# A mixture-of-experts block whose tokens are bucketed by pair of experts instead of by expert

## The chip, the cores and the metric

The kernel runs on one core of a Trainium2 chip. The metric is device microseconds (us) of one execution. The engines are TensorE (PE, with its weight loads listed as PEld), VectorE (DVE), ScalarE (ACT), GpSimd (POOL) and SyncE (SP); SP issues the plain and the transposing DMAs here, POOL the indirect ones.

## The reference, cut to what matters

The block has 32 sequences of 256 tokens, 128 wide: 8192 tokens, 64 tiles of 128. The first half is a linear attention, the second half a feed-forward layer of 8 experts with 512 hidden units each, of which every token uses two.

```
h = layernorm(x) * (1 + ca) + sa
x = x + ga * attention(h)
h = layernorm(x) * (1 + cb) + sb
gate = softmax(h @ w_gate.T);  scores, idx = top_k(gate, 2)
for the two experts e of a token:  y_e = gelu(h @ W1[e] + b1[e]) @ W2[e] + b2[e]
x = x + gb * (scores[0] * y_idx0 + scores[1] * y_idx1)
```

The reference computes every expert for every token; the kernel only those that a token has chosen, by sorting token rows in DRAM.

## The kernel before, in words

**Attention stage.** The 16 pairs of sequences (4 tiles each) go through a software pipeline. `steps` (line 230) is called by PE, ACT and DVE with their own step function; each runs steps -1 to 3 written out, two hardware loops of 2 and 3 turns with two steps each, and steps 14 to 17 written out. The step leaves the attention result in `X`, the gate logits in `LGT`, and, with the second layernorm applied, the token rows in `ROW`: each row is 256 f16 numbers, a high and a low part of 128 (512 bytes).

**Routing.** Tiles form three groups of 24, 24 and 16 (`GPAIRS`, line 23). After the last step of a group, `route` runs: DVE (lines 823 to 884) picks the two experts of each token, PE counts with two matmuls (lines 1102, 1103), DVE turns the counts into one DRAM row for each of the two copies of a token (`POS`), packed by expert, and into the list of experts (`EXPT`). All engines take up the next step behind it.

**Scatter.** POOL (line 477) then sends each tile's rows to the group's DRAM buffer `slot_rows` twice, once for each expert: 2 indirect DMAs of 128 rows a tile, 128 in all. SP has zeroed that buffer during the attention stage (line 363).

**Feed-forward stage.** Each group's buffer is cut into slots of 256 rows of one expert. Space for rounding up gives 31 + 31 + 23 = 85 slots (`ST`, line 33). `ffn_loop` (line 247) goes through them, eight to a turn. For a slot, SP loads 256 rows with one transposing DMA (line 345), PE multiplies 12 times by the first weights (line 1115), ACT applies GELU (line 637), DVE splits the result in two f16 parts (lines 942, 944), PE multiplies 24 times by the second weights (line 1127), DVE adds the bias (line 953), and SP stores the 256 rows of the outcome (line 353). The ring has four slots: the load of slot t waits until PE is done with the first weights of slot t-4, and behind it in SP's queue stands the store of slot t-8 (`ring`, line 355). Each engine reads the slot's expert from `EXPT` into a register (line 261), four at a time.

**Gather and mix.** When all slots of a group are stored, POOL gathers the two outcomes of its tokens with two indirect DMAs a tile (line 494), 128 in all, four tiles (a chunk) at a time into a ring of eight chunks. DVE mixes a chunk with four instructions (lines 963 to 975), of which one stands behind every second slot of `ffn_loop` from turn `MIX0` on, and the rest behind the last slot. SP sends the finished chunk out (line 402). So gathers and mixing of the first two groups run beside the slots of the later ones.

Of the kernel before, what the change touches and what calls it, by code (L numbers as in the profile page):

```python
# [6 lines left out]
def build_adaln_block(nc, A):  # L7
# [3 lines left out]
    ds = bass.ds  # L11
# [11 lines left out]
    GPAIRS = (6, 6, 4)  # L23
# [6 lines left out]

    SLOT, SH = 2 * TOK, 2
    RING = 4
    ST = tuple(2 * TOK * n // SLOT + E - 1 for n in GT)
    S0 = tuple(sum(ST[:g]) for g in range(GROUPS + 1))
    SLOTS = S0[-1]
# [3 lines left out]
    JT = 2 * TOK * GTM // 2 // SLOT  # L39
# [8 lines left out]
    ZERO0 = tuple(sum(-(-s // ZS) for s in ST[:g]) for g in range(GROUPS + 1))  # L48
    MIX0 = S0[1] // BODY + 3
# [3 lines left out]
    with ctx:  # L53
# [69 lines left out]
        RT = sb("RT", [128, 12, GTM * E], f32)  # L123
        RS = sb("RS", [128, 12, GTM], f32)
        RC16 = sb("RC16", [128, GTM * E], f16)
        CW = sb("CW", [128, 2, TILES], f32)
        POS = sb("POS", [128, 2 * TILES], u32)
        EXPT = sb("EXPT", [128, SLOTS], i32)
        slot_ends = sb("slot_ends", [128, 3, E], f32)
        CMP = sb("CMP", [128, max(ST) * E], f32)  # L130
        iotaf = sb("iotaf", [128, 512], f32)
        iota_e = sb("iota_e", [128, GTM * E], f32)
        iota_j = sb("iota_j", [128, E * JT], f32)
        iota_s = sb("iota_s", [128, max(ST) * E], f32)
        notfirst = sb("notfirst", [128, E * TILES], f32)
# [14 lines left out]
        zero = sb("zero", [128, 2 * D], f16)  # L150
# [17 lines left out]
        xg = [nc.dram_tensor(f"slot_rows{g}", [ST[g] * SLOT, 2 * D], f16).ap() for g in range(GROUPS)]  # L168
        yg = [nc.dram_tensor(f"slot_out{g}", [ST[g] * SLOT, D], f32).ap() for g in range(GROUPS)]
# [8 lines left out]
        zero_ready, zeroed = sem("zero_ready"), [sem(f"zeroed{g}") for g in range(GROUPS)]  # L178
# [24 lines left out]
        scattered = [sem(f"scattered{g}") for g in range(GROUPS)]  # L203
# [43 lines left out]
        def ffn_loop(eng, stages, mix=None):  # L247
# [15 lines left out]
            def turn(n, steps=BODY, mix=None):  # L263
                static = isinstance(n, int)
                for k in range(steps):
# [9 lines left out]
                    if mix and k % 2:  # L275
                        mix(n - MIX0, n - MIX0, k // 2)

            fetch(0, 0)
            turn(0)
            if mix:  # L280
                with eng.Fori(1, MIX0) as n:
                    turn(n)
                with eng.Fori(MIX0, TURNS) as n:
                    turn(n, mix=mix)
            else:
                with eng.Fori(1, TURNS) as n:
                    turn(n)
# [20 lines left out]
        def _(sp):  # L308
# [25 lines left out]
            xgu = [t.rearrange("(n p) d -> n p d", p=SLOT) for t in xg]  # L334
            ygu = [t.rearrange("(n t p) d -> n p t d", p=128, t=SH) for t in yg]

            def load(g, n, k):

                t = RING * n + k
                if isinstance(n, int):  # L340
                    g = bisect(S0, t) - 1
                    if t == S0[g]:
                        sp.wait_ge(scattered[g], 16 * 2 * GT[g])
# [3 lines left out]
            def store(g, n, k):  # L347

                t = RING * n + k
                if isinstance(n, int):  # L350
                    g = bisect(S0, t) - 1
# [3 lines left out]
            def ring(n, g=None, h=None):  # L355

                for k in range(RING):
                    if not isinstance(n, int) or RING * n + k < SLOTS:
                        load(g, n, k)
                    if not isinstance(n, int) or LAG <= RING * n + k < SLOTS + LAG:  # L360
                        store(h, n - LAG // RING, k)

            def clear(n):

                for g, a in enumerate(ZERO0[1:]):
                    if ZERO0[g] <= n < a:
                        s = (n - ZERO0[g]) * ZS
                        rows = xg[g][s * SLOT:min(s + ZS, ST[g]) * SLOT, :].rearrange("(t p) d -> p t d", p=128)
                        sp.dma_start(rows, zero[:].rearrange("p (o d) -> p o d", o=1).broadcast_to([128, rows.shape[1], 2 * D])
                                     ).then_inc(zeroed[g], 16)  # L370

            sp.wait_ge(zero_ready, 1)
            for p in range(LOOPED, PAIRS):
                sp.wait_ge(fold_ready, p - EARLY + 1)
                if p > LOOPED + 1:
# [5 lines left out]
            ring(0)  # L381
# [4 lines left out]
            n = LAG // RING  # L386
            cuts = sorted(S0[1:] + tuple(s + LAG for s in S0[1:-1]))
            for cut in cuts:
                if cut // RING - n > 1:
                    with sp.Fori(n, cut // RING) as m:  # L390
                        ring(m, bisect(S0, RING * n) - 1, bisect(S0, RING * n - LAG) - 1)
                    n = cut // RING
                while n <= cut // RING:
                    ring(n)
                    n += 1
            while RING * n < SLOTS + LAG:
                ring(n)
                n += 1
# [5 lines left out]
            for k in range(RING):  # L404
                sp.wait_ge(y_out[k], 16 * stored(k, SLOTS))

        @block.gpsimd
        def _(pool):
# [18 lines left out]
            lists = ((iota_e, GTM * E, [[0, GTM], [1, E]]), (iota_j, E * JT, [[0, E], [SLOT, JT]]),  # L427
                     (iota_s, max(ST) * E, [[1, max(ST)], [0, E]]))
            for n, (t, size, pattern) in enumerate(lists):
                if n:  # L430
                    pool.wait_ge(iota_done, 3 + 2 * n)
                nc.gpsimd.iota(io[:, 0:size], pattern=pattern, base=0, channel_multiplier=0).then_inc(iota_done, 1)
                pool.wait_ge(iota_done, 4 + 2 * n)
                nc.gpsimd.tensor_copy(t[:], io[:, 0:size]).then_inc(iota_done, 1)
            nc.gpsimd.affine_select(out=upper[:], in_=upper[:], compare_op=ALU.is_gt, fill=0.0, base=0,
                                    pattern=[[1, 128]], channel_multiplier=-1).then_inc(route_const, 1)
            for g in range(GROUPS):
                nf = notfirst[:, E * G0[g]:E * (G0[g] + GT[g])].rearrange("p (e t) -> p e t", t=GT[g])
                nc.gpsimd.affine_select(out=nf, in_=nf, compare_op=ALU.is_gt, fill=0.0, base=0,
                                        pattern=[[0, E], [1, GT[g]]], channel_multiplier=0).then_inc(route_const, 1)  # L440
# [36 lines left out]
            def scatter(g):  # L477
                pool.wait_ge(zeroed[g], 16 * (ZERO0[g + 1] - ZERO0[g]))
# [8 lines left out]
            def gather(c, g):  # L487
# [3 lines left out]
                for k in range(2):  # L491
                    for t in range(CH):
                        o, i = ((c % YRING) * 2 * CH + k * CH + t) * D, k * TILES + c * CH + t
                        nc.gpsimd.indirect_dma_start(  # L494
                            YG[:, o:o + D], None, yg[g],
                            bass.IndirectOffsetOnAxis(ap=POS[:, i:i + 1], axis=0)).then_inc(gathered[c % 2], 16)

            def landed(c):

                pool.wait_ge(gathered[c % 2], 16 * 2 * CH * (c // 2 + 1))  # L500
                nc.gpsimd.memset(flag[:, c:c + 1], 0.0).then_inc(rows_in, 1)

            for g in range(GROUPS):
                scatter(g)
            for g in range(GROUPS):
                pool.wait_ge(scattered[g], 16 * 2 * GT[g])
            for g in range(GROUPS):
                for k in range(RING):
                    pool.wait_ge(y_out[k], 16 * stored(k, S0[g + 1]))
                for c in range(G0[g] // CH, (G0[g] + GT[g]) // CH):  # L510
# [655 lines left out]
```

## Time and profile before

| | us |
|---|---|
| three runs | 836.80, 836.33, 833.39 (median 836.33) |
| the profiled execution | 839.31 |
| its span, first to last instruction | 837.6 |
| PE busy / DVE busy / ACT busy / POOL busy | 415.3 / 464.4 / 300.8 / 328.0 |
| indirect DMAs on POOL | 256: 128 scatters (125.7 us busy), 128 gathers (132.5 us busy) |
| mean granted TensorE clock | 0.73 of full |

The span is what the stages below share out; the 1.7 us between span and time lie around the instructions. A busy time counts an engine's own work; register operations, waits and the issue of DMAs are not in it, so SP has no busy time, and its work is read from the rows marked SPq. "Idle before <- x" gives what ended a wait; "issue" is a wait for nothing that the profile shows, "remote" for something that it doesn't know.

### The profile page before, as it was taken

The numbers are of one execution on the slowest core, as the hardware profiler recorded it, in microseconds if no ns is written. First come the engines' busy times: TensorE is split into PE (matmuls) and PEld (weight loads), VectorE is DVE, ScalarE is ACT, GpSimd is POOL, SyncE is SP. The second block draws the span as 40 slices with busy tenths as digits, with TensorE's granted clock in tenths as the row PEclk, the third lists the DMA queues.
The fourth block names the chain that finished last, engine by engine and source line by source line (L and its number), as shares of the span: only waits on it lengthen the run. The fifth ranks groups of instructions, "written<-read, shape, count | busy, mean of one in ns | idle before, by whom it ended". The sixth has DMA issues, their size and how long they took to land.

```text
span 837.6 us, 14799 instructions
## 1 busy us (share of the span) xinstructions
PE 415.3 (50%) x4184; PEld 350.7 (42%) x4185; DVE 464.4 (55%) x1076; ACT 300.8 (36%) x650; POOL 328.0 (39%) x382
## 2 busy tenths in 40 slices
PE   3545643400476400336359998112999931797000
PEld 3434633300365300325149997001998820685000
DVE  6688778600488600465148886001899920686854
ACT  1434764201387201234036665001666610453000
POOL 3550197577100577105720003773000275421673
PEclk9967876655598655567569999555999965798555
DMA  3970122011243111032124333121333431331532
GB/s 83 309 256 1 54 71 83 32 54 51 68 126 99 36 54 50 31 86 54 63 60 97 94 99 95 51 53 47 94 91 93 99 75 44 82 101 51 148 95 65
DMA packets 127358, 68.97 MB, mean 82 GB/s; under 512 B 53472, under 2 KB 122720, under 8 KB 127072
## 3 DMA queue, kind: packets, MB, share of 16 engines
q1 hardware_dynamic: 119136, 51.82, 23.0%
q0 software_dynamic: 8192, 16.79, 6.9%
q8 instruction: 13, 0.21, 0.1%
q14 instruction: 17, 0.14, 0.1%
HBM read 21.75 MB, written 34.90 MB: 68 GB/s over the span
## 4 chain that ended last, share of the span: by engine, by line
PE 37%; issue 21%; DVE 17%; another core or an unknown queue 13%; POOL 5%; ACT 3%; DMA 2%; DVEq 1%; ACTq 0%; SPq 0%; POOLq 0%
PE psA L1127 16%; PE psA L1115 8%; POOL ROW L494 4%; PE psV L1115 4%; PE psH L1115 4%; DVE ATT L740 2%; PE psH L1025 2%; DMA X<-in_x 1%; DVE stats L683 1%; DVE w_bound L909 1%; DVE X L801 1%; DVE stats L808 1%; ACT ATT L574 1%; DVE AM L763 1%
## 5 line engine op out<-in xcount | busy, mean ns | idle before, releaser
L494 POOL DMA_INDIRECT ROW<-slot_out,POS x128 | 132.5, 1035 | 266.8 <-DMA slot_out<-VP 178.6
L1127 PE MATMUL psA<-WST,ATT 128*128 x2040 | 153.5, 226 | 76.0 <-issue 74.3
L483 POOL DMA_INDIRECT slot_rows<-ROW,POS x128 | 125.7, 982 | 154.9 <-DVE EXPT L884 108.8
L1127 PEld LDWEIGHTS psA<-WST,ATT 128*128 128x128 f16 x2040 | 131.2, 101 | 96.6 <-issue 89.3
L942 DVE TENSOR_SCALAR ATT<-ATT,f_scales 128x1024 f16<-128x1024 f32 x85 | 64.1, 754 | 169.7 <-remote 140.3
L637 ACT ACTIVATE ATT<-psA,b1T,f_scales 128x256 f32<-128x256 f32 x172 | 83.0, 563 | 92.8 <-remote 51.2
L944 DVE SCALAR_TENSOR_TENSOR ATT<-ATT,f_scales 128x1024 f16<-128x1024 f32 x85 | 109.2, 1284 | 3.0
L1115 PE MATMUL psA<-WT,WST 128*128 128x256 f16 x516 | 72.9, 286 | 39.3 <-issue 35.6
L637 ACT ACTIVATE ATT<-psV,b1T,f_scales 128x256 f32<-128x256 f32 x84 | 42.8, 560 | 126.9 <-remote 90.5
L1115 PEld LDWEIGHTS psA<-WT,WST 128*128 x516 | 49.1, 101 | 53.0 <-issue 45.8
L1025 PE MATMUL psH<-ident,ATT 128*128 128x128 f32 x64 | 16.2, 401 | 98.5 <-DVE ATT L740 98.5
L763 DVE TENSOR_TENSOR AM<-psA,mask 128x512 f32<-128x512 f32 x16 | 11.0, 686 | 87.5 <-remote 86.0
L1025 PEld LDWEIGHTS psH<-ident,ATT 128*128 128x128 f32 x64 | 10.3, 198 | 106.7 <-DVE ATT L740 106.7
L1016 PE MATMUL psQK<-ATT,wqk 128*64 128x256 f32 x64 | 13.3, 500 | 70.3 <-issue 59.2
L614 ACT ACTIVATE ATT<-psX,modT 128x256 f32<-128x256 f32 x32 | 16.3, 559 | 79.1 <-issue 41.7
L637 ACT ACTIVATE ATT<-psH,b1T,f_scales 128x256 f32<-128x256 f32 x84 | 42.7, 566 | 0.0
L1115 PE MATMUL psH<-WT,WST 128*128 128x256 f16 x252 | 36.8, 279 | 10.3 <-issue 10.3
L953 DVE SCALAR_TENSOR_TENSOR VP<-psA,f_scales,b2B 128x256 f32<-128x256 f32 x85 | 40.5, 478 | 1.9 <-PE psA L1127 1.9
L1115 PE MATMUL psV<-WT,WST 128*128 128x256 f16 x252 | 37.2, 285 | 1.9 <-issue 1.8
L1016 PEld LDWEIGHTS psQK<-ATT,wqk 128*64 128x64 f32 x64 | 3.8, 161 | 75.1 <-issue 67.5
L1115 PEld LDWEIGHTS psH<-WT,WST 128*128 x252 | 25.0, 100 | 14.4 <-issue 11.2
L559 ACT ACTIVATE RL<-psQK 128x256 f32<-128x256 f32 x16 | 6.0, 378 | 62.1 <-remote 39.7
(202 smaller groups left out, 786.2 us busy)
## 6 DMA issues: line engine op xcount, KB each, us to landing
slot_out<-VP SPq DMA_DIRECT2D x85, 128.0 KB
slot_rows<-zero SPq DMA_DIRECT2D x8, 1024.0 KB, 5.3
X<-in_x SPq DMA_DIRECT2D x8, 512.0 KB, 7.5
WST<-in_W SPq DMA_DIRECT2D x2, 2048.0 KB, 11.6
out<-X SPq DMA_DIRECT2D x16, 256.0 KB
slot_rows<-zero SPq DMA_DIRECT2D x3, 896.0 KB, 4.8
slot_rows<-ROW,POS POOLq DMA_INDIRECT x128
GA<-gate_rows SPq DMA_DIRECT2D x1, 2048.0 KB, 10.1
```

The costliest lines, as they stand in the source:

```text
L483: nc.gpsimd.indirect_dma_start(xg[g], bass.IndirectOffsetOnAxis(ap=POS[:, k * TILES + t:k * TILES + t + 1], axis=0), ROW[:, t * 2 * D:(t + ...
L494: nc.gpsimd.indirect_dma_start(YG[:, o:o + D], None, yg[g], bass.IndirectOffsetOnAxis(ap=POS[:, i:i + 1], axis=0)).then_inc(gathered[c % 2 ...
L637: last = nc.scalar.activation(G[:, k % 2, m * SLOT:(m + 1) * SLOT], psU[k % 2][m // 2][:, m % 2 * SLOT:(m % 2 + 1) * SLOT], ACT.Gelu, bias ...
L740: return nc.vector.tensor_scalar(out, x, mean, rstd, ALU.subtract, ALU.mult)
L763: nc.vector.tensor_tensor(blocks[0], blocks[1], mask[:].rearrange("p (a o c) -> p a o c", a=1, o=1).broadcast_to([128, 2, 2, TOK]), ALU.mu ...
L942: nc.vector.tensor_scalar(GH[:, k % 2, :], G[:, k % 2, :], f_scales[:, 3:4], None, ALU.mult).then_inc(ghigh_ready, 1)
L944: nc.vector.scalar_tensor_tensor(out=GL[:, k % 2, :], in0=G[:, k % 2, :], scalar=f_scales[:, 3:4], in1=GH[:, k % 2, :], op0=ALU.mult, op1= ...
L953: nc.vector.scalar_tensor_tensor(out=halves(YR[:, k, :]), in0=halves(psD[k % 2][:, 0:SH * D]), scalar=f_scales[:, 4:5], in1=bias, op0=ALU. ...
L1016: last = mm(psQK[b * 64:(b + 1) * 64, 0:SEQ], wqk[:], HT[:, j, b * SEQ:(b + 1) * SEQ], start=True, stop=True)
L1025: last = nc.tensor.transpose(psH[:, t * D:(t + 1) * D], XN2[:, t * D:(t + 1) * D], ident[:])
L1115: last = mm(o, W1S[:, ds(e * 2 * FF + a * FF + m * 128, 128)], XT[:, k, b * SLOT:(b + 1) * SLOT], start=(c == 0), stop=(c == 2))
L1127: last = mm(psD[k % 2][:, h * D:(h + 1) * D], a[:, k % 2, i:i + TOK], W2S[:, ds(e * 2 * FF + b * FF + m * D, D)], start=(m == 0 and c == 0 ...
```

## The change

Each token is put into the bucket of its unordered pair of experts, of which there are 28 (`NB`), and is written once. A bucket has a fixed place in the DRAM buffer `pair_rows` and is read in blocks of 128 rows; there are at most 91 (`BLOCKS`). Each expert runs over the blocks of its 7 pairs, and a slot is two blocks of one expert, which need not be neighbours: 95 slots instead of 85. Tables with the address of each block to load and to store, and the expert of each slot, are made on chip after the last route. An outcome row has 256 f32 numbers: the lower expert's in the first half, the higher one's in the second. One gather of 1024-byte rows fetches both. There are four groups of 16 tiles.

- `route` keeps the choice of experts, but makes the pair's number and ranks tokens among 28 buckets instead of 8.
- `tables` is new: some 53 DVE instructions up to the point where `table_ready` is raised, with five PE transposes inside, then 16 for the places of the gather.
- SP pads the end of each of the 28 buckets with a DMA of zeros after the last route, waits for the tables, for all scatters and pads, and only then loads the first slot. It issues two transposing DMAs and two stores a slot, at addresses that it reads into registers, 16 for every four slots.
- PE, ACT and DVE begin the slots at `table_ready`. Gathers begin when all slots are stored; mixing is no longer in `ffn_loop`.
- What SP zeroes in the attention stage is now `pair_out`, with as many bytes a DMA.

```diff
-    GPAIRS = (6, 6, 4)
+    GPAIRS = (4, 4, 4, 4)
...
+    NB = E * (E - 1) // 2
+    CAP = TILES * TOK + TOK
+    BLOCKS = TILES + NB - 1
...
-    ST = tuple(2 * TOK * n // SLOT + E - 1 for n in GT)
-    SLOTS = S0[-1]
+    SLOTS = (2 * BLOCKS + E) // SH
...
-            for g, (first, end) in enumerate(((0, 2), (2, 5))):
+            for first, end, kind, g in ((0, 1, first_loop, 0), (1, 2, first_loop, None), (2, 3, {}, 1), (3, 5, {}, 2)):
                 with eng.Fori(first, end) as n:
                     for k in range(2):
-                        step(2 * n + 4 + k, k, n + 2, **(first_loop if g == 0 else {}))
-                route(g)
+                        step(2 * n + 4 + k, k, n + 2, **kind)
+                if g is not None:
+                    route(g)
...
-                sp.dma_start_transpose(XT[:, k, :].rearrange("p (c r) -> p c r", c=2), xgu[g][t - S0[g]]).then_inc(xt_in[k], 16)
+                for h in range(SH):
+                    b = sp.snap(taken[SH * k + h], min_val=0, max_val=NOWHERE)
+                    sp.dma_start_transpose(XT[:, k, h * SLOT:(h + 1) * SLOT].rearrange("p (c r) -> p c r", c=2),
+                                           xrows[b]).then_inc(xt_in[k], 16)
...
-                sp.dma_start(ygu[g][t - S0[g]], YR[:, k, :].rearrange("p (t d) -> p t d", t=SH)).then_inc(y_out[k], 16)
+                for h in range(SH):
+                    r = sp.snap(given[SH * k + h], min_val=0, max_val=SH * TOK * (BLOCKS + SH * SLOTS))
+                    sp.dma_start(yrows[ds(r, SH * TOK), :].rearrange("(p s) d -> p s d", s=SH)[:, 0, :],
+                                 YR[:, k, h * D:(h + 1) * D]).then_inc(y_out[k], 16)
...
+                if loads:
+                    sp.load(taken, LOADS[0:1, ds(SH * RING * n, SH * RING)])
+                if stores:
+                    sp.load(given, STORES[0:1, ds(SH * RING * (n - LAG // RING), SH * RING)])
...
+            sp.wait_ge(pads_ready, 1)
+            for p in range(0, NB, RING):
+                sp.load(taken[0:RING], PADS[0:1, p:p + RING])
+                for k in range(RING):
+                    r = sp.snap(taken[k], min_val=0, max_val=NB * CAP - TOK)
+                    sp.dma_start(xbuf[ds(r, TOK), :], blank).then_inc(padded, 16)
+            sp.wait_ge(table_ready, 1)
+            sp.wait_ge(zeroed, 16 * ZEROS)
+            sp.wait_ge(nowhere_in, 16)
+            sp.wait_ge(scattered, 16 * TILES)
+            sp.wait_ge(padded, 16 * NB)
+            ring(0)
...
                 for t in range(G0[g], G0[g] + GT[g]):
-                    for k in range(2):
-                        nc.gpsimd.indirect_dma_start(
-                            xg[g], bass.IndirectOffsetOnAxis(ap=POS[:, k * TILES + t:k * TILES + t + 1], axis=0),
-                            ROW[:, t * 2 * D:(t + 1) * 2 * D], None).then_inc(scattered[g], 16)
+                    nc.gpsimd.indirect_dma_start(
+                        xbuf, bass.IndirectOffsetOnAxis(ap=POSX[:, t:t + 1], axis=0),
+                        ROW[:, t * 2 * D:(t + 1) * 2 * D], None).then_inc(scattered, 16)
...
+                for t in range(CH):
+                    o, i = ((c % YRING) * CH + t) * 2 * D, c * CH + t
+                    nc.gpsimd.indirect_dma_start(
+                        YG[:, o:o + 2 * D], None, ybuf[0:BLOCKS * TOK, :],
+                        bass.IndirectOffsetOnAxis(ap=POSY[:, i:i + 1], axis=0)).then_inc(gathered[c % 2], 16)
...
+            for k in range(RING):
+                pool.wait_ge(y_out[k], 16 * SH * stored(k, SLOTS))
+            for c in range(CHUNKS):
+                gather(c)
...
-            dve.wait_ge(pos_ready, GROUPS)
-            ffn_loop(dve, ((-1, split, False), (-3, rows, True)), mix)
+            dve.wait_ge(table_ready, 1)
+            ffn_loop(dve, ((-1, split, False), (-3, rows, True)))
...
-            for first, last in ((TURNS - MIX0, YRING), (YRING, CHUNKS)):
+            for first, last in ((0, YRING), (YRING, CHUNKS)):
                 with dve.Fori(first, last) as c:
                     for part in range(4):
-                        mix(c, c - first // YRING * YRING, part)
+                        mix(c, c - first, part)
...
+                tt(tb(OH), pid.rearrange("p (t o) -> p t o", o=1).broadcast_to([128, gt, NB]),
+                   iota_b[:].rearrange("p (o b) -> p o b", o=1).broadcast_to([128, gt, NB]), ALU.is_equal).then_inc(choice_ready, 1)
...
+                link(nc.vector.tensor_copy(bt(a), psH[:, 0:gt * NB].rearrange("p (t b) -> p b t", b=NB)))
+                link(nc.vector.tensor_tensor_scan(b[:, 0:gt * NB], notfirst[:, 0:gt * NB], a[:, 0:gt * NB], 0.0, ALU.mult, ALU.add))
+                link(tt(a[:, 0:gt * NB], b[:, 0:gt * NB], a[:, 0:gt * NB], ALU.subtract))
+                link(tt(bt(c), bt(a), fill[:].rearrange("p (b o) -> p b o", o=1).broadcast_to([128, NB, gt]), ALU.add))
...
+                link(tt(tb(b), tb(a), tb(OH), ALU.mult))
+                link(nc.vector.tensor_reduce(PLACE[:, first:first + gt], tb(b), AX.X, ALU.add))
+                nc.vector.tensor_copy(POSX[:, first:first + gt], PLACE[:, first:first + gt]).then_inc(pos_ready, 1)
+
+            def tables():
+
...
+                nc.vector.tensor_copy(PADS[:], fill[0:1, :]).then_inc(pads_ready, 1)
...
+                for e in range(E - 1):
+                    p = e * (2 * E - 1 - e) // 2
+                    nc.vector.tensor_copy(GRID[:, e, e + 1:E, :], QUANT[:, p:p + E - 1 - e, :])
+                    last = nc.vector.tensor_copy(GRID[:, e + 1:E, e, :], QUANT[:, p:p + E - 1 - e, :])
...
+                dve.wait_ge(val_turned, 1)
+                pairs = lambda ap: ap.rearrange("p (h s) -> p s h", h=SH)
+                rows_of = lambda t: t[:].rearrange("p (s h) -> p s h", h=SH)
+                nc.vector.tensor_copy(rows_of(LOADS), pairs(psX[0:1, 0:SH * TOK]))
+                nc.vector.tensor_copy(rows_of(STORES), pairs(psQK[0:1, 0:SH * TOK]))
+                nc.vector.tensor_copy(EXPT[:], psQK[0:1, SH * TOK:SH * TOK + TOK]).then_inc(table_ready, 1)
...
-                n = GT[g] * E
-                mm(psV[:, 0:n], upper[:], RC16[:, 0:n], start=True, stop=True)
+                n = GT[g] * NB
+                mm(psV[:, 0:n], upper[:], OH[:, 0:n], start=True, stop=True)
```

## Rows read from the trace of the kernel before

**Rows 1.** Windows by stage: start:end, length, busy us (instructions) by engine, clock, DMA, GB/s.
```profile
153.20:215.40 62.20, 10.71 (x68) 8.62 (x68) 6.82 (x31) 7.03 (x16) 46.31 (x48) 0.55 0.15 51
215.40:279.40 64.00, 38.52 (x342) 32.55 (x342) 49.84 (x196) 40.59 (x94) 0.00 (x0) 0.77 0.34 92
279.40:345.70 66.30, 11.35 (x68) 9.21 (x68) 7.12 (x31) 7.11 (x16) 45.99 (x48) 0.55 0.14 48
...
382.20:774.00 391.80, 267.31 (x3056) 225.56 (x3054) 217.20 (x271) 165.20 (x341) 130.45 (x139) 0.81 0.31 77
774.00:837.60 63.60, 0.00 (x0) 0.00 (x0) 39.69 (x49) 0.00 (x0) 36.86 (x37) 0.52 0.37 101
```
**Rows 2.** Timeline of DVE and POOL around the first two scatters.
```profile
161.47 0.17 DVE L814 TENSOR_SCALAR rstd<-meanvar 128x4 f32<-128x4 f32 x1
...
212.88 0.96 POOL L483 DMA_INDIRECT slot_rows<-ROW,POS  x1 [0.30 <-issue]
215.39 0.69 DVE L763 TENSOR_TENSOR AM<-psA,mask 128x512 f32<-128x512 f32 x1 [42.73 <-remote]
...
279.42 0.96 POOL L483 DMA_INDIRECT slot_rows<-ROW,POS  x1 [65.58 <-DVE EXPT L884]
...
345.68 0.69 DVE L763 TENSOR_TENSOR AM<-psA,mask 128x512 f32<-128x512 f32 x1 [43.25 <-remote]
```
**Rows 3.** Timeline of PE inside the second scatter.
```profile
290.14 0.18 PEld L1092 LDWEIGHTS psA<-MR,SIG 32*128 32x128 f32 x1 [1.27 <-issue]
...
290.85 0.27 PE L1092 MATMUL psA<-MR,SIG 32*128 32x129 f32 x1 [1.15 <-issue]
```
**Rows 4.** Windows of the feed-forward stage, line 942 alone (one instruction a slot).
```profile
382.20:429.70 47.50, 3.05 (x4) 0.64 0.21 61
429.70:515.10 85.40, 23.34 (x31) 0.99 0.39 93
515.10:583.40 68.30, 1.51 (x2) 0.57 0.23 58
```
**Rows 5.** Timeline of DVE in the second and third route.
```profile
266.05 0.35 DVE L838 TENSOR_REDUCE RS<-LGT 128x24 f32<-128x192 f32 x1
...
278.48 0.18 DVE L884 TENSOR_SCALAR EXPT<-iotaf 128x31 int32<-128x31 f32 x1
...
370.82 0.29 DVE L838 TENSOR_REDUCE RS<-LGT 128x16 f32<-128x128 f32 x1
...
377.74 0.42 DVE L862 TENSOR_TENSOR_SCAN RT<-notfirst,RT 128x128 f32<-128x128 f32 x1
...
382.00 0.18 DVE L884 TENSOR_SCALAR EXPT<-iotaf 128x23 int32<-128x23 f32 x1
```
**Rows 6.** Single lines: operation, count, ns min/median/max, first and last start us.
```profile
L345 SPq DMA_TRANSPOSE WT<-slot_rows x85: 1187/1192/1292, 266.6 to 748.0; - x85
...
L261 PEldq TENSOR_LOAD <-EXPT x22: 320/333/519, 380.2 to 753.0; - x22
```
**Rows 7.** Timeline of SP: the first four loads, and one slot in the loop.
```profile
266.60 5.20 SPq L345 DMA_TRANSPOSE WT<-slot_rows  x4
...
461.10 1.20 SPq L345 DMA_TRANSPOSE WT<-slot_rows  x1
462.60 0.38 SPq L353 DMA_DIRECT2D slot_out<-VP  x1
```
**Rows 8.** Timeline of POOL and DVE behind the last slot.
```profile
778.65 1.28 POOL L494 DMA_INDIRECT ROW<-slot_out,POS  x1 [20.17 <-DVE X L975]
...
791.63 0.94 POOL L494 DMA_INDIRECT ROW<-slot_out,POS  x1 [0.30 <-issue]
...
811.17 0.94 POOL L494 DMA_INDIRECT ROW<-slot_out,POS  x1 [0.30 <-issue]
...
833.97 0.69 DVE L975 TENSOR_TENSOR X<-X,ROW  x1
```
**Rows 9.** DMA queue of the indirect DMAs: packets, MB, share of 16 engines' span.
```profile
q0 software_dynamic: 8192, 16.79, 6.9%
```

More of the change, by code:

```diff
@@ L47, in build_adaln_block @@
     ZS = 8
-    ZERO0 = tuple(sum(-(-s // ZS) for s in ST[:g]) for g in range(GROUPS + 1))
-    MIX0 = S0[1] // BODY + 3
+    ZEROS = -(-BLOCKS // ZS)
     KB = FF // 128
@@ L274, in turn @@
                                 eng.snap(held[(k + d) % BODY], min_val=0, max_val=E - 1) if needs else None)
-                    if mix and k % 2:
-                        mix(n - MIX0, n - MIX0, k // 2)
             fetch(0, 0)
             turn(0)
[L280 to L287, printed above, removed]
+            with eng.Fori(1, TURNS) as n:
+                turn(n)
             turn(TURNS, SLOTS - TURNS * BODY - min(d for d, _, _ in stages))
@@ L332, in _ @@
             sp.dma_start(b2B[:], A["b2"].rearrange("(o e) d -> o (e d)", o=1).broadcast_to([128, E * D])).then_inc(w_in, 16)
[L334 to L337 removed]
+            xrows = xbuf.rearrange("(n r) d -> n r d", r=TOK)
+            yrows = ybuf.rearrange("r (s d) -> (r s) d", s=SH)
+            taken = [sp.alloc_register(f"block{k}") for k in range(SH * RING)]
@@ L339, in load @@
+            given = [sp.alloc_register(f"rows{k}") for k in range(SH * RING)]
+            def load(n, k):
                 t = RING * n + k
[L340 to L343, printed above, removed]
                 ge(sp, up_done, t - RING + 1)
-                sp.dma_start_transpose(XT[:, k, :].rearrange("p (c r) -> p c r", c=2), xgu[g][t - S0[g]]).then_inc(xt_in[k], 16)
@@ L357, in ring @@
                 for k in range(RING):
[L358 to L361, printed above, removed]
+                    if k in loads:
+                        load(n, k)
+                    if k in stores:
+                        store(n - LAG // RING, k)
             def clear(n):
[L365 to L370, printed above, removed]
+                if n < ZEROS:
+                    a, b = n * ZS, min((n + 1) * ZS, BLOCKS)
+                    rows = ybuf[a * TOK:b * TOK, :].rearrange("(t p) d -> p t d", p=128)
+                    sp.dma_start(rows, zero[:].rearrange("p (o d) -> p o d", o=1).broadcast_to([128, b - a, 2 * D])
+                                 ).then_inc(zeroed, 16)
@@ L435, in _ @@
             nc.gpsimd.affine_select(out=upper[:], in_=upper[:], compare_op=ALU.is_gt, fill=0.0, base=0,
                                     pattern=[[1, 128]], channel_multiplier=-1).then_inc(route_const, 1)
[L437 to L440, printed above, removed]
+            nf = notfirst[:].rearrange("p (b t) -> p b t", t=GTM)
@@ new lines, in route @@
+                tt(row(7), row(5), row(6), ALU.min)
+                tt(row(8), row(5), row(6), ALU.max)
+                tt(row(9), row(5), row(6), ALU.is_lt)
+                link(tt(row(10), row(3), row(4), ALU.subtract))
+                stt(out=row(11), in0=row(7), scalar=3.0, in1=row(7), op0=ALU.add, op1=ALU.mult)
+                link(tt(row(12), row(9), row(10), ALU.mult))
+                pid = PID[:, first:first + gt]
+                tt(row(13), row(12), row(4), ALU.add)
+                tt(row(14), row(3), row(12), ALU.subtract)
@@ new lines, in route @@
+                link(stt(out=pid, in0=row(11), scalar=-0.5, in1=row(8), op0=ALU.mult, op1=ALU.add))
+                tt(tb(OH), pid.rearrange("p (t o) -> p t o", o=1).broadcast_to([128, gt, NB]),
+                   iota_b[:].rearrange("p (o b) -> p o b", o=1).broadcast_to([128, gt, NB]), ALU.is_equal).then_inc(choice_ready, 1)
+                for k in range(2):
+                    tt(CW[:, first:first + gt, k], row(13 + k), row(2), ALU.mult)
+                ge(dve, rank_done, g + 1)
+                a, b, c = (RB[:, k, :] for k in range(3))
@@ L886, in scales, with route_or_tables @@
+            def route_or_tables(g):
+                route(g)
+                if g == GROUPS - 1:
+                    tables()
             def scales():
```

270 lines of the change are left out of this document (163 added, 107 removed).

## The prediction, made before the changed kernel ran

> **What bounds the kernel now.** I read the windows by stage first, then the timeline inside the stages that looked too long. Of 837.6 us, two stretches of 62.2 and 66.3 us in the attention stage hold almost no work: DVE has 6.8 and 7.1 us in them, PE 10.7 and 11.4, while POOL issues 48 indirect DMAs in each [rows 1]. Between them the same steps keep DVE busy for 49.8 of 64.0 us [rows 1]. So a group's scatter does not run beside the attention steps: it stops them. The timeline shows how. The scatter starts at 153.2; DVE works on as usual up to 161.5, has one instruction after that, and the next one at 215.39, just behind the last indirect DMA, which is issued at 212.88 [rows 2]. The second scatter does the same from 279.42 to 345.68 [rows 2]. PE's rows inside it come one instruction at a time, 0.7 us apart, with "issue" ahead of them [rows 3]. All engines run for some 8.5 us into a run of indirect DMAs and then crawl until it ends.
>
> The feed-forward stage shows it again. Its windows, by the one DVE instruction that each slot has, give 31 slots in 85.4 us without indirect DMAs, 2.77 us a slot; but 4 slots in 47.5 us beside the last scatter, and 2 in 68.3 us beside the first 48 gathers [rows 4]. 85 slots at 2.77 would be 235 us, and the stage takes 391.8 [rows 1]: about 156 us are lost to indirect DMAs. Behind the last slot come 63.6 us of gathers and mixing [rows 1].
>
> **The change part by part.** The sum is made against the span of 837.6 us; 1.7 us lie around it, and this execution's 839.3 is 3.0 above the median of the runs.
>
> *The scatters during attention.* At the usual ratio of 64.0 us per 49.8 us of DVE work, the work in the two stretches would take 8.8 and 9.1 us, so 53 and 57 us are lost; they go: -111. In their place are three runs of 16 DMAs. One DMA takes 0.96 and 0.30 to the next [rows 2], so a run lasts 20.2 us. What it costs isn't shown for this length; the bounds are nothing and 25 us (the whole run and the 2.6 to 6 us until DVE works again [rows 2]). By the long runs, 8.5 us are free and some 3.5 follow: 15 each, +45 (0 to 75). The fourth run is in the handover below.
>
> *The routes.* DVE does them alone, and the others wait. The third one took 11.4 us for 16 tiles, the second 12.6 for 24 [rows 5]. A reduction costs 0.29 us at 128 elements and 0.35 at 192 [rows 5], so about 0.6 at the 448 of 16 tiles times 28 pairs. The first half of the route, some 6.3 us for 16 tiles (370.82 to just before the scan at 377.74 [rows 5]), loses two instructions and gains ten tiny ones at about 0.15: 7.3. Then come eight at 448 elements: six at 0.6, the scan at 1.1 (0.42 at 128 [rows 5]) and the sum with PSUM at about 1.2; with two small ones, the hop to PE and the gaps 7.3. That is 14.6 us. Against 12.6 and 11.4, and 2 more for the first, four routes add 22 us.
>
> *The handover.* Now PE starts its slots as the last route ends. Afterwards three chains start there. POOL's 16 scatters: 21 us and 2 to land. DVE's tables: 53 instructions at about 0.22 (the smallest take 0.18 [rows 5]) and a hop to PE: 13 us if nothing slows them, but the scatter runs beside them, so some 25. SP's 28 pads: at 0.38 a DMA [rows 7], some 0.2 for address and wait, and 7 register reads of 0.33 [rows 6], 19 us, and about 28 beside the scatter. The first load then takes two issues and its landing, about 5. So PE starts 33 us after the last route (27 to 42): +33. Zeroing, constants and POOL's memsets cost nothing: they lie in the attention stage and in POOL's idle start, and the zeroed bytes are the same.
>
> *The slots.* The crawl beside indirect DMAs goes, as no indirect DMA is left in this stage, and mixing leaves DVE's queue. PE alone would need 95 times 2.77, 263 us, and 8 for filling and draining. But SP's queue gets longer. Now a slot costs it one transposing load of 1.19 [rows 6], 0.30 to the store (wait, address) and 0.38 for it [rows 7], 2 us with the next wait: hidden under PE's 2.77. Afterwards it is two loads of T each, 0.11 apart (four in 5.20 us [rows 7]); two stores, 0.68 and, without the wait, 0.53; 16 registers for every four slots, at 0.33 for a read of four [rows 6], so 0.33 a slot; and 0.15 for the addresses: 2T + 1.9. T, the issue of a transposing load of half the size, isn't shown: it lies between 0.60, half, and 1.19, no gain. The plain DMA of 128 KB costs 0.38 [rows 7], so I take 0.38 as what every DMA costs and halve the other 0.81: T = 0.79, and a slot is 3.5 us (3.1 to 4.3). SP becomes the bound. The first 8 slots have no stores and go at PE's pace (22 us), 83 at SP's (290), and the last four and the last rows take 14: 326 us in place of 391.8: -65.
>
> *Behind the slots.* The last stores land about 4 us after the last outcome. Then POOL issues 64 gathers, of 1024-byte rows. Alone a gather of 512-byte rows comes every 1.25 us; beside DVE's mixing eight took 13.0, 1.62 each [rows 8]. With half the descriptors per chunk DVE's four instructions, about 3.9 us, fill two thirds of POOL's time, so 1.38: 88 us. Bytes should not show: all 256 indirect DMAs used 6.9% of the DMA engines' span [rows 9], 0.23 us each, so twice as much stays under 1.25. The bounds are 1.25 (80 us) and 2.5 (160). The last chunk's landing, mixing and output take 8 us (now the output goes 0.2 us after 833.97 [rows 8] and the span ends at 837.6). Sum 100, in place of 63.6: +36.
>
> The sum: 837.6 - 111 + 45 + 22 + 33 - 65 + 36 = 797.6, with the 1.7 around it 799: I say **800**.
>
> **The rivals.** *The queue stays hidden.* If T is at its lower end, and SP's register work is shorter than I add it up (2T + 1.6), a slot costs SP 2.8 us, PE sets the pace and the stage takes 271 us: 744. For it: PE, ACT and DVE lose every other delay. Against it: 0.38 alone, for a plain DMA, speaks for a fixed part. Chance 0.17.
>
> *Short runs cost little.* If the crawl only bites where an engine turns back in a loop, three runs of 16 might cost nothing: 800 - 45 = 755. For it: DVE's long wait holds the end of a loop turn. Against it: PE crawls in the middle of a step [rows 3]. The Trainium skill says, in Runtime: NRT & Kernel Launch, Instruction fetch mechanics, that a taken branch out of the window of fetched instructions stops an engine until the target is fetched; as the new loops turn back once instead of three times, by that rule the time would be this rival's. Chance 0.08.
>
> *Halved loads cost as much as whole ones* (the slower side). If the issue of a transposing load has one price, T = 1.19, a slot takes SP 4.3 us and the slots 22 + 357 + 14 = 393: 866. It decides from 3.94 us a slot on, T = 1.02, where the gain is gone. For it: no row shows a price of SP's that goes by size. Against it: a transposing load costs three times a plain store of as many bytes, so it does some work that the store doesn't, which I take to go by the piece. The Trainium skill's rule in DMA: Bandwidth & Descriptors, Rules for kernel authors, speaks against this change: many small transfers should be made one large one, as under 64 KB overhead is most of the price. Each half load here has 64 KB; no row shows one, and by the rule the time would be nearer to this rival's. Chance 0.13.
>
> *Gathers cost by the byte.* At 2.5 us the 64 gathers take 160 us: 872. Rows 9 speak against it. Chance 0.07.
>
> *The stalls aren't the indirect DMAs'.* If something else stops the engines, the 111 us stay beyond the 45: 866. The 31 slots at full pace without indirect DMAs [rows 4] speak against it. Chance 0.03.
>
> **How the numbers follow.** My own case has 0.52, and reaches from 770 to 832 (bursts, handover, SP's small terms). A measurement of this kernel can tell about 0.5% from no change, 4 us. Faster: 0.46 of the 0.52, and 0.25 of the first two rivals; slower: 0.23 of the last three, and 0.02; same: 0.04. The range runs from the first rival to the third, 742 to 866, and leaves out the gathers by the byte and the ends.
>
> **What would show it.** Right: three stretches of 20 us with some 12 us of idle DVE; about 33 us between the last route and the first matmul of the slots; loads of SP of about 0.8 us, and PE waiting for them 0.7 us a slot; no crawl in the slots; 64 gathers 1.3 to 1.4 us apart. Wrong: a slot at 2.8 us (PE sets the pace) or above 3.9 (no gain left), gathers over 2 us apart, or engines that crawl where POOL is idle.

## The result, and the profile after

The changed kernel takes 894.2 us (median of 10 executions, 873.8 to 896.7) against 837.5 for the kernel before beside it (10 executions). Two of its executions lie at 874 and 877, the others at 892 to 897, and the ratio of 1.045 (interval 1.040 to 1.050) sets only the two fast ones against the kernel before, while the medians alone would give 1.068. The forecast was 800 and a gain; either way the change loses, so it missed the sign. The profiled execution took 894.3 us, with a span of 892.6. The stages of the changed kernel, in windows as in [rows 1] (the columns are PE, PEld, DVE, ACT, POOL): three bursts of scatters, the handover (from the last route to the first matmul of the slots), the slots, and what comes behind them:

```profile
158.78:180.34 21.56, 5.99 (x26) 0.66 0.15 49
202.93:225.96 23.03, 7.43 (x31) 0.65 0.14 47
268.35:291.27 22.92, 7.36 (x33) 0.65 0.14 47
...
330.35:366.00 35.65, 1.26 (x6) 0.54 (x7) 17.42 (x73) 0.00 (x0) 15.89 (x16) 0.50 0.29 85
366.00:770.40 404.40, 322.68 (x3420) 254.57 (x3420) 233.55 (x285) 184.52 (x381) 0.00 (x0) 0.96 0.24 61
770.40:892.60 122.20, 0.00 (x0) 0.00 (x0) 52.82 (x64) 0.00 (x0) 65.93 (x80) 0.51 0.36 104
```

(The first three windows show DVE alone.) Set against the kernel before and the forecast, by the two profiled spans:

| | before | forecast | after |
|---|---|---|---|
| start to the end of the last route | 382.2 | 338 | 330.35 |
| to the first matmul of the slots | 0 | 33 | 35.65 |
| slots | 391.8 | 326 | 404.4 |
| behind the slots | 63.6 | 100 | 122.2 |

The first two steps came as forecast, to 8 and 3 us. Of the 95 us by which the sum missed, 78 stand in the slots and 22 behind them.

**The slots.** SP's line of the loads (count, then ns min/median/max) and who waited for them, and the same for the stores:

```profile
L357 SPq DMA_TRANSPOSE WT<-pair_rows x190: 1167/1173/2351, 362.0 to 758.0; - x190
...
  PE psA L1225: 65.1, 29
  PE psV L1225: 3.3, 6
...
L366 SPq DMA_DIRECT2D pair_out<-VP x190: 327/333/1157, 389.8 to 771.1; - x190
...
  DVE VP L1063: 153.9, 88
```

Half a load costs 1.173 us where the whole one cost 1.192 (medians, [rows 6]): halving the load did not halve its issue. PE waits 35 times for loads, 68.4 us in all, of which 25.6 are the handover's. DVE's outcome rows wait far longer, 88 times and 153.9 us, for the store of four slots ago to leave their buffer, as the stores stand in the same queue behind the loads. SP's timeline over four slots, from one register read to the next:

```profile
456.95 2.49 SPq L357 DMA_TRANSPOSE WT<-pair_rows  x2
459.74 0.99 SPq L366 DMA_DIRECT2D pair_out<-VP  x2
460.94 2.51 SPq L357 DMA_TRANSPOSE WT<-pair_rows  x2
463.72 0.89 SPq L366 DMA_DIRECT2D pair_out<-VP  x2
464.81 2.48 SPq L357 DMA_TRANSPOSE WT<-pair_rows  x2
467.54 0.89 SPq L366 DMA_DIRECT2D pair_out<-VP  x2
468.58 2.48 SPq L357 DMA_TRANSPOSE WT<-pair_rows  x2
471.32 0.88 SPq L366 DMA_DIRECT2D pair_out<-VP  x2
474.12 1.18 SPq L357 DMA_TRANSPOSE WT<-pair_rows  x1
```

SP has no long pause: 2.5 for two loads, some 0.3 to the stores, 0.9 for two stores, 0.2 back, and 1.9 in place of 0.2 where the registers are read. From 456.95 to 474.12 that is 4.29 us a slot, and over all slots DVE's rows of L1063 come 4.17 apart (378.3 to 769.9, 94 steps). The page's chain of work that ended last, in shares of the whole span, is led by SP's loads and then its stores:

```profile
SPq L357 23%; SPq L366 6%; POOL ROW L523 3%; DVE ATT L769 2%; PE psA L1237 2%; DMA pair_out<-VP 2%; PE psH L1135 2%; DVE ROW L1073 1%; SPq L411 1%; DMA X<-in_x 1%; DVE stats L712 1%; DVEq L237 1%; DVE w_bound L1019 1%; PE psV L1225 1%
```

**The handover.** The timeline from the last route: DVE's places, SP's pads, the last of the tables, the first load, PE's first matmul:

```profile
330.18 0.17 DVE L914 CAST POSX<-PLACE 128x16 uint32<-128x16 f32 x1
...
331.17 28.94 SPq L411 DMA_DIRECT2D pair_rows<-zero  x28
...
341.10 0.27 DVE L975 CAST EXPT<-psQK 1x128 int32<-1x128 f32 x1
...
362.05 6.53 SPq L357 DMA_TRANSPOSE WT<-pair_rows  x5
365.96 2.31 PE L1225 MATMUL psA<-WT,WST 128*128 128x256 f16 x10 [25.57 <-DMA WT<-pair_rows]
```

The tables are ready at 341.4, 11 us behind the route and not slowed as forecast (25); the pads are the longest of the three chains, to 360.1.

**Behind the slots.** DVE's timeline of the mixing, one chunk at its full pace and then three:

```profile
799.78 1.23 DVE L1073 TENSOR_TENSOR ROW<-ROW,CW  x1 [1.61 <-POOL flag L530]
...
815.61 1.23 DVE L1073 TENSOR_TENSOR ROW<-ROW,CW  x1 [5.62 <-issue]
818.40 0.69 DVE L1077 TENSOR_TENSOR ROW<-ROW  x1 [1.57 <-issue]
...
832.40 1.23 DVE L1073 TENSOR_TENSOR ROW<-ROW,CW  x1 [7.71 <-issue]
...
849.21 1.23 DVE L1073 TENSOR_TENSOR ROW<-ROW,CW  x1 [7.72 <-issue]
...
856.20 0.69 DVE L1085 TENSOR_TENSOR X<-X,ROW  x1 [0.71 <-DVE ROW L1082]
...
888.92 0.69 DVE L1085 TENSOR_TENSOR X<-X,ROW  x1
```

From 808 on, DVE waits for "issue", its instructions 2.8 us apart, a chunk in 16.8 us instead of 5.4. POOL goes on until its ring is full and it waits for DVE, from 851.3 to 857.2; in that pause DVE's crawl ends:

```profile
773.52 0.99 POOL L523 DMA_INDIRECT ROW<-pair_out,POSY  x1 [422.44 <-DMA pair_out<-VP]
774.82 0.95 POOL L523 DMA_INDIRECT ROW<-pair_out,POSY  x1 [0.30 <-issue]
...
857.16 0.94 POOL L523 DMA_INDIRECT ROW<-pair_out,POSY  x1 [5.83 <-DVE X L1085]
```

When the last gather is out, at 862.9, DVE has seven chunks left and mixes them without a wait for POOL, to 889.6. The gathers themselves come 1.25 us apart (1.65 once a chunk while DVE mixes at full pace), as with rows of half the size [rows 8]: the bytes don't show.

### The profile page after: what moved, and what is told of

Same layout as the page of the kernel before. It is cut to its first block, busy times and chain, and to the rows that moved or that the text cites. A ratio compares the mean times of both kernels' runs of the same rounds, so it can differ in the third digit from the quotient of the medians.

```text
span 892.6 us, 16589 instructions
## 1 busy us (share of the span) xinstructions
PE 475.1 (53%) x4551; PEld 381.0 (43%) x4552; DVE 527.5 (59%) x1219; ACT 320.1 (36%) x691; POOL 197.2 (22%) x261
## 4 chain that ended last, share of the span: by engine, by line
SPq 35%; DVE 20%; issue 15%; PE 10%; DMA 4%; another core or an unknown queue 4%; DVEq 4%; POOL 3%; ACT 3%; ACTq 0%; POOLq 0%
SPq L357 23%; SPq L366 6%; POOL ROW L523 3%; DVE ATT L769 2%; PE psA L1237 2%; DMA pair_out<-VP 2%; PE psH L1135 2%; DVE ROW L1073 1%; SPq L411 1%; DMA X<-in_x 1%; DVE stats L712 1%; DVEq L237 1%; DVE w_bound L1019 1%; PE psV L1225 1%
## 5 line engine op out<-in xcount | busy, mean ns | idle before, releaser
L1237 PE MATMUL psA<-WST,ATT 128*128 x2280 | 177.3, 225 | 32.3 <-DVE VP L1063 31.1
L1237 PEld LDWEIGHTS psA<-WST,ATT 128*128 128x128 f16 x2280 | 147.7, 100 | 70.4 <-issue 54.2
L523 POOL DMA_INDIRECT ROW<-pair_out,POSY x64 | 64.6, 1009 | 446.1 <-DMA pair_out<-VP 422.4
L666 ACT ACTIVATE ATT<-psA,b1T,f_scales 128x256 f32<-128x256 f32 x192 | 92.6, 563 | 128.8 <-PE psA L1225 128.4
L1063 DVE SCALAR_TENSOR_TENSOR VP<-psA,f_scales,b2B 128x256 f32<-128x256 f32 x95 | 45.9, 484 | 155.8 <-DMA pair_out<-VP 153.9
L1054 DVE SCALAR_TENSOR_TENSOR ATT<-ATT,f_scales 128x1024 f16<-128x1024 f32 x95 | 122.0, 1284 | 3.4
L513 POOL DMA_INDIRECT pair_rows<-ROW,POSX x64 | 62.6, 979 | 130.0 <-DVE POSX L914 111.4
L1073 DVE TENSOR_TENSOR ROW<-ROW,CW x16 | 19.6, 1226 | 43.0 <-issue 23.3
L1225 PEld LDWEIGHTS psV<-WT,WST 128*128 x282 | 24.0, 98 | 13.8 <-issue 10.2
L1144 PE MATMUL psA<-VP,AM 128*128 128x129 f32 x64 | 19.1, 398 | 17.0 <-ACT AM L594 8.6
L603 ACT ACTIVATE ATT<-psH,modT 128x256 f32<-128x256 f32 x32 | 16.3, 560 | 32.4 <-PE psH L1135 29.4
```

The costliest lines, as they stand in the source:

```text
L513: nc.gpsimd.indirect_dma_start(xbuf, bass.IndirectOffsetOnAxis(ap=POSX[:, t:t + 1], axis=0), ROW[:, t * 2 * D:(t + 1) * 2 * D], None).then ...
L523: nc.gpsimd.indirect_dma_start(YG[:, o:o + 2 * D], None, ybuf[0:BLOCKS * TOK, :], bass.IndirectOffsetOnAxis(ap=POSY[:, i:i + 1], axis=0)). ...
L666: last = nc.scalar.activation(G[:, k % 2, m * SLOT:(m + 1) * SLOT], psU[k % 2][m // 2][:, m % 2 * SLOT:(m % 2 + 1) * SLOT], ACT.Gelu, bias ...
L1054: nc.vector.scalar_tensor_tensor(out=GL[:, k % 2, :], in0=G[:, k % 2, :], scalar=f_scales[:, 3:4], in1=GH[:, k % 2, :], op0=ALU.mult, op1= ...
L1063: nc.vector.scalar_tensor_tensor(out=halves(YR[:, k, :]), in0=halves(psD[k % 2][:, 0:SH * D]), scalar=f_scales[:, 4:5], in1=bias, op0=ALU. ...
L1073: nc.vector.tensor_tensor(y, y, cw, ALU.mult).then_inc(mix_link, 1)
```

## The experiments

The theory after the result: SP's queue sets the pace of the slots, since the issue of a transposing load has one price whatever its size; and the mixing loses some 20 us to a crawl beside the gathers. Rivals: the landing of the loads, the doubled stores, the address registers, or PE itself.

**One load a slot.** The changed kernel, with the second load of each slot gone:

```diff
-                for h in range(SH):
-                    b = sp.snap(taken[SH * k + h], min_val=0, max_val=NOWHERE)
-                    sp.dma_start_transpose(XT[:, k, h * SLOT:(h + 1) * SLOT]...
+                b = sp.snap(taken[SH * k], min_val=0, max_val=NOWHERE)
+                sp.dma_start_transpose(XT[:, k, 0:SLOT]...
...
```

> Leaves out the load of each slot's second block: one transposing DMA of 128 rows a slot, whose rows PE uses for both blocks; all else is the changed kernel. Theory (SP's queue sets the pace, and a load of half the size costs the 1.17 us of a whole one): a slot falls from 4.2 us to about 2.95, the slots from 412 us to about 290, and the time from 894 to 770 to 780. Rival (DVE waits for the stores to land, 154 us in all, so the ring of four buffers sets the pace): the slot stays near 4.2 us and the time over 880. Rival (the price is register reads and stores): the slot falls by less than 0.5 us, the time stays over 850.

Its profiled execution took 772.7 us; a second one, without a profile, took 818.4 at a mean granted clock of 0.66 against 0.78. The window of 50 us in the middle of its slots has 17 slots by PE's counts (608 matmul records at 36 a slot), 2.9 us each, and PE busy in 48.5 of it:

```profile
450.00:500.00 50.00, 48.51 (x608) 42.92 (x606) 41.41 (x51) 32.56 (x68) 0.00 (x0) 1.00 0.24 63
```

With one issue of 1.17 us less in SP's queue PE sets the pace again. Stores and registers were left as they are, and DVE's waits for stores fell from 153.9 to 24.5 us all the same, so both rivals of the expectation go.

**The price of one load.** A kernel of 32 transposing loads alone, four of each size, in place of the block:

```diff
+            for n, (r, c) in enumerate(SIZES):
+                for k in range(4):
+                    d = turned[:, k, 0:b * r].rearrange("p (c r) -> p c r", c=b)
+                    sp.dma_start_transpose(d, src[0:r, 0:c]).then_inc(in_[k], 16)
```

> Computes nothing of the block (the output is zeros): SP issues four transposing loads in a row of each of eight sizes, 32 to 512 rows by 128 or 256 columns. Theory (the issue has one price): 128 by 256 and 256 by 256 both take 1.15 to 1.2 us, as do the smaller ones. The prediction's step (0.38 fixed and the rest by the piece): 0.8 us for 128 by 256, 0.6 for 64 by 256, 2.0 for 512 by 256.

SP's line in windows of one size each: 32, 128 and 512 rows of 256, then 128 rows of 128 (64 and 256 rows lie between):

```profile
L36 SPq DMA_TRANSPOSE turned<-src x4: 1214/1232/1243, 10.9 to 14.8; - x4
...
L36 SPq DMA_TRANSPOSE turned<-src x4: 1170/1247/1247, 23.5 to 27.3; - x4
...
L36 SPq DMA_TRANSPOSE turned<-src x4: 1226/1302/1303, 36.3 to 40.3; - x4
L36 SPq DMA_TRANSPOSE turned<-src x4: 1120/1232/1235, 43.9 to 47.6; - x4
```

From 16 to 256 KB the median goes from 1.23 to 1.30 us: a price of some 1.23 by the load and next to nothing by the row, where the prediction's step would go from under 0.6 to 2.0.

**The kernel before with its loads, and with its stores, in halves.** The two parts of the change that lengthen SP's queue, each alone, where nothing else has changed:

```diff
-                sp.dma_start_transpose(XT[:, k, :]..., xgu[g][t - S0[g]]).then_inc(xt_in[k], 16)
+                for h in range(SH):
+                    sp.dma_start_transpose(XT[:, k, h * SLOT:(h + 1) * SLOT]...,
+                                           xgu[g][t - S0[g]][h * TOK:(h + 1) * TOK, :]).then_inc(xt_in[k], 16)
...
```

> The kernel before with each load of 256 rows made as two of 128. Theory: SP's slot goes from 2.0 to 3.3 us and passes PE's 2.77, so the stretches without indirect DMAs (60 slots) lose about 0.5 us a slot, and the time goes from 838 to 860 to 880. The prediction's step: SP's slot is 2.6 us and stays hidden, 838 within 4.

```diff
-                sp.dma_start(ygu[g][t - S0[g]], YR[:, k, :]...).then_inc(y_out[k], 16)
+                for h in range(SH):
+                    sp.dma_start(ygu[g][t - S0[g]][:, h, :], YR[:, k, h * D:(h + 1) * D]).then_inc(y_out[k], 16)
...
```

> The kernel before with each store of 256 rows made as two of 128. Theory: SP's slot goes from 2.0 to about 2.5 us and stays under PE's 2.77: 838 within 4. Rival (the doubled stores are what costs): 855 or more.

The split loads took 862.4, a ratio of 1.032 (1.027 to 1.038); the split stores 834.2, a ratio of 0.997 (0.994 to 1.001), no difference that can be told. SP's timeline of the first shows why: two loads and one store keep it busy for 3.25 us a slot at the fastest, above PE's 2.77 [rows 4].

```profile
461.27 2.47 SPq L346 DMA_TRANSPOSE WT<-slot_rows  x2
463.99 0.37 SPq L355 DMA_DIRECT2D slot_out<-VP  x1
464.52 2.46 SPq L346 DMA_TRANSPOSE WT<-slot_rows  x2
```

A second store adds some 0.5 to a slot and hides under PE as long as the load is one. In the changed kernel it doesn't: there everything that SP issues adds up.

**The stores on another queue.** The changed kernel with both stores of a slot, and the read of their addresses, issued by ACT behind a later GELU:

```diff
-                if stores:
-                    sp.load(given, STORES[0:1, ds(SH * RING * (n - LAG // RING), SH * RING)])
...
-            ffn_loop(act, ((0, gelu, True),))
+            ffn_loop(act, ((0, gelu, True), (-RING, store, False)))
```

> The changed kernel with both stores of a slot issued by ACT, four slots behind its GELU, instead of SP. Theory (SP's queue sets the pace): SP's slot falls from 4.2 to about 3.0 us; ACT has 2.25 us of GELU and some 1.0 of DMA issue, 3.3 if they add up; so a slot is 3.0 to 3.4, and the time 894 - 95 x 1.0 = about 795 (775 to 815). Rival (the way through DRAM sets the pace, not the issue): over 850.

It took 779.6, a ratio of 0.931 (0.927 to 0.935) to the kernel before, and the change now gains. The profiled execution, 779.1, is 115 us under the changed kernel's, and the slots are where: 290 us (366.4 to 656.1) in place of 404, while the mixing crawls in both. The first line is the window in the slots (17 in 50 us, PE busy), the second SP's loads in the timeline, with no store between them; 190 issues of 1.17 us (the median) are 222 of its 282 us, so SP now has time to spare:

```profile
450.00:500.00 50.00, 48.41 (x611) 42.94 (x607) 41.23 (x52) 32.67 (x68) 0.00 (x0) 1.00 0.35 89
```
```profile
362.55 282.39 SPq L355 DMA_TRANSPOSE WT<-pair_rows  x190
```

The Trainium skill, *DMA: Bandwidth & Descriptors*, Rules for kernel authors, says that DMAs spread over engines move no more bytes, and save only the time of their issue. The trace agrees, and here that time was the bound: the DMA engines' share in the slots rose from 0.24 to 0.35, as a slot fell from 4.17 to 2.94 us.

**Without the early scatters.** The kernel before with the scatters of its first two groups left out:

```diff
-            for g in range(GROUPS):
-                scatter(g)
+            scatter(GROUPS - 1)
...
```

> Leaves out the scatters of the first two groups in the kernel before (their slots read zeros). Theory (the indirect DMAs stop the attention steps): the two stretches go, 111 us, and the time is about 727 (715 to 740). Rival (something else stops the engines): over 800.

724.8 us, a ratio of 0.865 (0.861 to 0.869): 112 us less, where the forecast had 111 for the stalls. So the stalls come with the indirect DMAs.

**Where the crawl bites.** Two kernels ask whether the crawl needs an engine that turns back in a loop: the kernel before with its attention steps written out, and the changed kernel with its mixing written out:

```diff
-                with eng.Fori(first, end) as n:
+                for n in range(first, end):
```

> The kernel before with the attention steps written out, without hardware loops; its scatters are the same. If engines stop beside indirect DMAs only where a loop turns back: the two stretches of 62 and 66 us lose most of their 111 us, and the time falls to 730 to 780. If they crawl on any instructions that they haven't got yet: 838 within 15.

```diff
-            for first, last in ((0, YRING), (YRING, CHUNKS)):
-                with dve.Fori(first, last) as c:
+            for c in range(CHUNKS):
...
```

> The changed kernel with the 64 mixing instructions behind the slots written out instead of two hardware loops. Theory (DVE's loop crawls beside the gathers because a loop turn has to have its instructions fetched again, and in most executions that falls into the run of gathers): no crawl, about 100 us behind the last slot instead of 123, the time 870 to 876 in all executions. Rival (any instructions of DVE crawl beside gathers): 890 to 897 in most.

The first took 835.7, a ratio of 0.998 (0.996 to 1.000), and DVE still waits 33 and 16 us in its first scatter, the second time up to 216.39, after the last indirect DMA at 210.38:

```profile
198.19 0.69 DVE L763 TENSOR_TENSOR AM<-psA,mask 128x512 f32<-128x512 f32 x1 [33.47 <-remote]
...
216.39 0.16 DVE L749 TENSOR_SCALAR DN<-psA 128x4 f32<-128x4 f32 x1 [15.83 <-remote]
```

So straight code stalls as well. The second took 880.4 (878.4 to 880.8, a ratio of 1.050), somewhat more than expected. That is 14 under the changed kernel's profiled execution, but 4 to 7 above its two at 874 and 877, of which no profile shows whether they crawled. All four executions lie together, and in the profiled one the mixing doesn't crawl and follows POOL's flags:

```profile
831.45 1.23 DVE L1073 TENSOR_TENSOR ROW<-ROW,CW 128x1024 f32<-128x1024 f32 x1 [2.78 <-POOL flag L530]
...
837.64 1.23 DVE L1073 TENSOR_TENSOR ROW<-ROW,CW 128x1024 f32<-128x1024 f32 x1 [2.78 <-POOL flag L530]
```

Now the gathers set the pace, at 6.19 us a chunk (1.55 a gather, more than the 1.38 of the forecast), and the part behind the slots takes 109.5 us. POOL's timeline shows one gather of each chunk, issued just as the mixing of another begins, at twice the usual duration, and the next one a little long:

```profile
831.57 1.93 POOL L523 DMA_INDIRECT ROW<-pair_out,POSY  x1 [0.22 <-issue]
833.80 1.15 POOL L523 DMA_INDIRECT ROW<-pair_out,POSY  x1 [0.30 <-issue]
835.25 0.94 POOL L523 DMA_INDIRECT ROW<-pair_out,POSY  x1 [0.30 <-issue]
```

So what isn't lost to the crawl is in part lost to DVE working beside POOL. What makes code crawl is not settled: in one place writing a loop out took the crawl away, in the other it did nothing. The two differ in length (64 instructions of one engine, against steps of four engines that wait for each other), but no run here separates that. The Trainium skill, *Runtime: NRT & Kernel Launch*, Instruction fetch mechanics, puts a stall at a taken branch whose target isn't among the instructions already fetched. The mixing agrees in that it lost its crawl with its loops, though the loop had turned back four times at full pace before (783.6 to 805.2); the attention steps, which stall without loops as with them, don't.

**The parts together.** The changed kernel with ACT's stores and the mixing written out, and then also with 12 of the 28 pads issued by ACT:

> The changed kernel with its stores issued by ACT and its mixing written out. Stores from ACT alone gave 779.6, mixing written out alone took 892 to 897 to 880.4 by keeping the crawl out of the tail. Theory: the two edits are in different stages and their gains add, 780 minus 12 to 16, 764 to 768, and every run at one level. Rival (DVE's gap behind the last slot, not the crawl, sets the tail): 778 or more.

```diff
-            for p in range(0, NB, RING):
+            for p in range(0, NB // 2 + 2, RING):
...
+            for p in range(NB // 2 + 2, NB, RING):
+                act.load(given[0:RING], PADS[0:1, p:p + RING])
+                for k in range(RING):
+                    r = act.snap(given[k], min_val=0, max_val=NB * CAP - TOK)
+                    act.dma_start(xbuf[ds(r, TOK), :], blank).then_inc(padded, 16)
```

> As the run before, and the last 12 of the 28 pads are issued by ACT. Theory (SP's 28.9 us of pads are the longest of the three chains of the handover): SP's 16 pads take 16.5 us, the first load then waits for POOL's 16 scatters, 22 to 23 us from the end of the last route with their landing, so PE starts 27 to 29 us behind the route in place of 35.6, and the time is 6 to 9 us under the run before. Rival (the pads are slowed by the scatters beside them, and so are those on ACT): under 3 us gained.

765.0 us (764.6 to 766.1, ratio 0.919, 0.914 to 0.924), and 754.2 (752.5 to 756.0, ratio 0.906, 0.900 to 0.911): the gains of ACT's stores and of the mixing add, and the second kernel computes the block in the least time here, 79 us under the one before beside it (832.8). Its handover in the timeline:

```profile
330.11 23.39 SPq L397 DMA_DIRECT2D pair_rows<-zero  x16
330.16 7.91 ACTq L676 DMA_DIRECT2D pair_rows<-zero  x12
...
359.38 2.74 PE L1230 MATMUL psA<-WT,WST 128*128 128x256 f16 x12 [17.08 <-DMA WT<-pair_rows]
```

ACT issued its 12 pads within 8.5 us of the start of the scatters. SP issued eight of its 16 in that time and needed another 15 us for the rest, so its pads stay the longest chain, with 23.4 us where 16.5 were expected: the rival was right for SP's pads and wrong for ACT's. PE started at 359.4 in place of 363.7, so the handover gave only 4.3 of the 10.8 us, less than the 6 to 9 expected. The other 6.4 are a slot of 2.87 us instead of 2.94 (DVE's rows of the outcome, 94 steps each); why it is shorter wasn't tried.

## Why the prediction was wrong

**The stalls and what replaces them: right.** Minus 111 against the measured 112. The three bursts, by DVE's work in their windows at the usual ratio of 64.0 to 49.8 [rows 1], lost 67.5 - 1.285 x 20.8 = 41 us, against 45. The last route took 13.9 us (316.5 to 330.35), against 14.6.

**The handover: right in size, wrong in its parts.** 35.65 against 33. The tables weren't slowed as the forecast had it (11 us, not 25), which cost nothing, as the pads decided, with 29 us where 28 were given for them.

**The slots: the step that failed.** "I take 0.38 as what every DMA costs and halve the other 0.81: T = 0.79." T, the issue of half a load, measured 1.17, so the formula 2T + 1.9 gives 4.24 us instead of 3.5; SP's line has 4.30, over 86 slots from 389.8 to 759.2. Of the 78 us most come from this one term: 2 x 0.38 us over the 83 slots that the sum puts at SP's pace are 63. Three slots more at that pace are another 13. One of the signs of being wrong came, a slot above 3.9 us. The structure was right, SP became the bound, and the third rival, with 0.13, is what happened: it said 393 us for the slots, and 404 were measured. The argument against that rival was that a transposing load costs three times a plain store of as many bytes, so that part of it must go by size. But one size can't show a part that goes by size; the only row had 256 rows in every load [rows 6]. Both ends were known, and the decision point lay in between (T = 1.02), yet the middle was given four times the rival's chance. The Trainium skill's rule, *DMA: Bandwidth & Descriptors*, Rules for kernel authors, that small transfers should be made one, pointed to the right side. The runs agree: a load of 16 KB and one of 256 KB keep SP for 1.23 and 1.30 us.

**Behind the slots: a second miss, of 22 us.** That the bytes don't show was right. The pace of 1.38 us came out near, 64 gathers in 89.4 us, but by luck: the eight gathers of [rows 8] span seven steps of 1.85 us, not eight of 1.62, and two thirds of even that surcharge would make 1.50. Where the mixing keeps up with them, a gather takes 1.55. What was left out is the crawl of DVE's own mixing: the prediction had seen engines crawl beside runs of 48 indirect DMAs, and then costed the longest run of all, 64, with DVE at full pace. For that it had a reason, as the kernel before mixes at full pace, four instructions in 4.1 us, beside 32 gathers from 778.65 to 826.4:

```profile
804.86 0.69 DVE L975 TENSOR_TENSOR X<-X,ROW  x1
...
808.94 0.69 DVE L975 TENSOR_TENSOR X<-X,ROW  x1
...
814.91 0.94 POOL L494 DMA_INDIRECT ROW<-slot_out,POS  x1 [0.30 <-issue]
```

In the changed kernel the mixing held until 35 us into the gathers and then crawled until POOL paused. Why one run crawls and the other doesn't stays open.

The idea of the change is not what lost: with the stores off SP's queue, where T no longer sets the pace, the time is 779.6.

## What to carry to other kernels

Count what each queue issues per step, in time and not in bytes, before a load is cut into halves: here the issue had its price by the piece, and the queue that was hidden under PE became the bound. Where a queue is the bound, the remedy needn't touch the idea of the change: moving two stores to a queue with room gave back 115 us. When a forecast turns on a size that no row shows, the middle of its bounds is no measurement: here the time lay at the end that the nearest row had.

## What was not expected of the hardware

- The issue of a transposing load took SP 1.23 to 1.30 us (medians) for 32 to 512 rows of 256, while a plain store took 0.33 to 0.38.
- ACT's issue of two stores a slot, 0.35 us each, didn't slow its GELU (0.56 us an instruction with and without them): the slots stayed at PE's pace, 2.94 us.
- SP's queue crawls as the engines do: beside the scatters of the handover it issued eight pads in the first 8.5 us and eight more in the next 15.
- The start of the crawl varies: the changed kernel's mixing crawled 35 us into the gathers, the kernel before's not at all beside 32 of them (47.7 us), and the attention steps 5 to 9 us into the scatters (DVE works to 163.7 and 277.2 in bursts that start at 158.8 and 268.35).
